# Three graph layers on 3125 nodes: ten products that nothing reads at the start, and two banks in turn for the first sums

### What is the reference?

```python
h  = x + L0(x)            # 64 edge types: mean over dst of (x[src] + rel_emb[type]) @ W_msg.T + b_msg,
x1 = layernorm(h)         #   plus x @ W_self.T + b_self
g  = swish(sage(x1, W1_l, W1_r, b1))     # sage(h) = mean over dst of h[src] @ W_l.T + b + h @ W_r.T
out = layernorm(x1 + sage(g, W2_l, W2_r, b2))
# 3125 nodes of 128 values, 53125 edges sorted by dst (both directions of 25000, and a loop at each node)
```

### Which lines change?

Ahead of the three products that open banks 6, 7 and 5, TensorE runs ten products of 128 by 512 into bank 6, and nothing reads what they leave. Chunks 0 to 3 add up in banks 4 and 6 in turn. A chunk of that stretch waits for the copy of the chunk two before it; chunk 1 waits until the nodes' own products have all been stored. The flag that starts a sum is set on a chunk's first product only, and no longer on the first product of its second part.

```diff
--- before.py
+++ after.py
@@ -77,6 +77,7 @@
 OWN = (7, 9, 11, 18)
 STORED = (15, 18, 19, 20)
 OWN_BANKS = (6, 7, 5)
+UNREAD = 10
 
 
 
@@ -180,7 +181,7 @@
 
 def summed_before(q):
 
-    return q - 1 if q <= EARLY else -1 if q == EARLY + 1 else q - 2
+    return q - 1 if q == EARLY else -1 if q in (0, 1, EARLY + 1) else q - 2
 
 
 def stored_in(slot):
@@ -316,6 +317,8 @@
         DEG = 7
 
         def sums_bank(q):
+            if q < POSTED:
+                return (4, 6)[q % 2]
             return 4 if q <= EARLY or slot_of(q) else 0
 
         TURN = 3
@@ -1021,15 +1024,17 @@
                         wait_copied(pe, READY[part])
                     if part == 0:
                         pe.wait_ge(x_hi, X_PIECES)
+                    elif at == 0 and q == 1:
+                        pe.wait_ge(own_stored, POSTED)
                     elif at == 0:
-                        pe.wait_ge(sum_ready, q)
+                        pe.wait_ge(sum_ready, summed_before(q) + 1)
                 for k in range(first, end):
                     b, which = products_of(part)[k]
                     if part == 0 and which:
                         pe.wait_ge(x_lo, low_piece(b) + 1)
                     last = nc.tensor.matmul(
                         ps[:, sums_bank(q), at:at + PART], table0[:, b, which, :],
-                        A[:, b, part * PART:(part + 1) * PART], start=k == 0,
+                        A[:, b, part * PART:(part + 1) * PART], start=k == at == 0,
                         stop=k + 1 == 2 * BLOCKS, skip_group_check=True)
                 if first < end == 2 * BLOCKS and at:
                     last.then_inc(agg_done, 1)
@@ -1143,6 +1148,12 @@
                                  iota[:, 0:CHUNK // PAIR, :], start=True, stop=False,
                                  skip_group_check=True).then_inc(opened, 1)
 
+            pe.wait_ge(constants, 2)
+
+            for _ in range(UNREAD):
+                nc.tensor.matmul(ps[:, OWN_BANKS[0], :], iota[:, 0:P // PAIR, :],
+                                 iota[:, 0:CHUNK // PAIR, :], start=True, stop=False,
+                                 skip_group_check=True)
             for bank in OWN_BANKS:
                 open_bank(bank)
             pe.wait_ge(cleared, 1)
```

### Where does the old version spend its time?

The page is one execution under the profiler, slowest core; times in us unless marked ns, Lnnn a source line. Parts: engine busy times, 40 slices in busy tenths (PEclk is TensorE's granted clock), DMA queues, the critical chain, the costliest instruction groups (busy, mean ns, idle before and its releaser), DMA issues.

```text
span 348.1 us, 9071 instructions
## 1 busy us (share of the span) xinstructions
PE 326.0 (94%) x3322; PEld 243.2 (70%) x3322; DVE 229.0 (66%) x592; ACT 176.7 (51%) x389; POOL 4.9 (1%) x18
## 2 busy tenths in 40 slices
PE   1689999999999999999999999999999999999990
PEld 0688799999999999999884654564564554554560
DVE  6989999999999999999337963303306315315404
ACT  3596787779779879779422431321332411220220
POOL 5000000000000000000000000000000000000000
PEclk9989999999999999999999999999999999999997
DMA  5702000000000000000200000000000011011011
GB/s 147 237 18 78 2 2 3 8 4 4 8 2 5 6 5 6 5 2 3 76 12 1 2 0 0 2 0 2 0 2 1 3 30 30 2 30 31 2 32 37
DMA packets 6957, 7.29 MB, mean 21 GB/s; under 512 B 653, under 2 KB 5888, under 8 KB 6912
## 3 DMA queue, kind: packets, MB, share of 16 engines
q1 hardware_dynamic: 6624, 6.25, 6.0%
q10 hardware_dynamic: 288, 0.43, 0.5%
HBM read 4.75 MB, written 1.60 MB: 18 GB/s over the span
## 4 chain that ended last, share of the span: by engine, by line
PE 87%; DVE 7%; ACT 1%; issue 1%; ACTq 0%; DVEq 0%
PE ps L1049 38%; PE ps L1030 18%; PE ps L975 18%; PE ps L1121 5%; PE ps L1131 3%; DVE hot L1286 2%; PE ps L1068 2%; DVE hot L1279 1%; PE ps L982 1%; DVE table L1296 1%; PE ps L992 1%; PE ps L1096 1%; ACT sum_first L828 1%; DVE table L1286 0%; PE ps L1012 0%
## 5 line engine op out<-in xcount | busy, mean ns | idle before, releaser
L1049 PE MATMUL ps<-counts,table 128*128 128x512 f16 (+1 forms) x736 | 135.2, 340 | 0.0
L910 ACT CAST counts<-ps 128x494 f32 x208 | 107.5, 576 | 33.5 <-PE ps L975 32.6
L1049 PEld LDWEIGHTS ps<-counts,table 128*128 128x128 f16 x736 | 60.6, 97 | 64.8 <-DVE table L1415 0.2
L1030 PE MATMUL ps<-counts,table 128*128 128x256 f16 x600 | 80.0, 271 | 1.0 <-ACT sum_first L828 0.8
L975 PE MATMUL ps<-hot 128*128 128x156 f16 (+1 forms) x592 | 67.7, 240 | 7.8 <-DVE hot L1286 7.6
L975 PEld LDWEIGHTS ps<-hot 128*128 128x128 f16 x592 | 53.1, 102 | 11.4 <-DVE hot L1286 9.6
L1286 DVE TENSOR_TENSOR hot<-iota,edges 128x1200 f16<-128x1200 f16 x74 | 57.3, 774 | 0.0
L1030 PEld LDWEIGHTS ps<-counts,table 128*128 128x128 f16 x600 | 52.0, 96 | 6.6 <-issue 1.3
L1279 DVE TENSOR_TENSOR hot<-iota,edge_rows 128x768 f16<-128x768 f16 x74 | 40.5, 548 | 3.1 <-PE ps L1012 2.7
L982 PE MATMUL ps<-window_hot,hot 128*128 128x19 f16 x296 | 42.5, 179 | 0.0
L851 ACT ACTIVATE scaled<-ps,rdeg 128x128 f32<-128x128 f32 (+1 forms) x75 | 21.7, 373 | 24.0 <-PE ps L1121 21.6
(11 more groups left out here) (149 smaller groups left out, 328.2 us busy)
## 6 DMA issues: line engine op xcount, KB each, us to landing
own_T<-x_turned SPq DMA_DIRECT2D x4, 256.0 KB, 2.6
table<-x_rows SPq DMA_DIRECT2D x1, 832.0 KB, 5.8
table<-x_rows SPq DMA_DIRECT2D x1, 768.0 KB, 4.2
out<-new_first SPq DMA_DIRECT2D x3, 256.0 KB
out<-hot SPq DMA_DIRECT2D x3, 256.0 KB, 2.3
sum_first<-x_turned SPq DMA_DIRECT2D x2, 256.0 KB, 4.4
counts<-counts SPq DMA_DIRECT2D x6, 53.0 KB
counts<-first_dst ACTq DMA_DIRECT2D x1, 208.0 KB, 3.6
```

What stands on the lines that cost most here:

```text
L910: nc.scalar.copy(A[:, HALVES[half], bass.ds(bases[group % 8], GROUP_W)], window(group, half)).then_inc(copied[half], 1)
L1030: last = nc.tensor.matmul(ps[:, sums_bank(q), at:at + PART], table0[:, b, which, :], A[:, b, part * PART:(part + 1) * PART], start=k == 0, ...
L1049: last = nc.tensor.matmul(ps[:, sums_bank(q), 0:nodes], table[:, b, which, :], A[:, b, at:at + nodes], start=b == which == 0, stop=b + 1 = ...
```

### How fast was the old version?

| | |
|---|---|
| time, median of 3 runs | 349.58 us (349.37 to 349.8) |
| profiled execution | 349.91 us, span 348.1 us |
| TensorE busy | 326.0 us (94%), 3322 products |
| VectorE busy | 229.0 us (66%) |
| ScalarE busy | 176.7 us (51%) |
| chain of work that ended last | TensorE 87%, VectorE 7%, ScalarE 1%, issue 1% |
| in that chain: aggregation after the build (line 1049) | 38% |
| aggregation in the build (line 1030) | 18% |
| counting (line 975) | 18% |

### What happened to the run time?

Change in run time: -0.4%.

The changed kernel takes 348.02 us, median of 6 runs (347.81 to 348.45), against 349.48 us for the kernel before, median of 6 runs (348.97 to 350.83). The ratio is 0.996, 95% interval 0.9947 to 0.9974: 1.46 us by the medians, and 0.9 to 1.9 us by the interval. The profiled execution took 348.10 us, with a span of 346.3 us.

A forecast was written before the change was run, and what follows sets the result against it. TensorE was taken to bound most of the span, with ScalarE setting the pace from its first copy until 24 us. Gains of 0.35 + 0.3 + 0.7 = about 1.35 us gave 348.2 us, range 347.1 to 349.5.

The forecast's parts named there:

- The banks: At the chunks' sums: two banks in turn remove TensorE's wait for the copy-out, 0.8 us over three chunks; counted 0.7 us.
- The first copy: At the first group: ten unread products leave TensorE at the higher clock, so first counts come about 0.35 us sooner.
- The slow clock at 20 to 24 us: ScalarE's idle time, 0.60 us at 24 to 26 us, comes from TensorE late by slow clock; 0.3 us counted as gain.
- The way to end slower: Slower, chance 0.09: warm TensorE idles more, clock falls later where products stand in line, costing about 1.5 us; 350.4 us.

### Why was the prediction right in the sum, and where its parts were off?

The prediction was 348.2 us, and the kernel takes 348.02 us; it forecast 1.35 us and 1.46 us came (349.48 less 348.02). The main cause is the wait for the sum just copied, which the two banks take away: the banks alone took 348.48 us against 349.47, 0.99 us less, and with that wait put back into the changed kernel the time was 349.02 us, 1.00 us more than without it. The rest, 0.3 to 0.5 us, comes with the ten products. Where a trace shows it, it is the head start of a TensorE that is at its upper clock for the first groups; not every execution has it.

**The banks: right in kind, too small.** The prediction said that TensorE no longer waits for a sum to be copied out, and counted 0.7 us from the 0.8 us that the waits listed over three chunks. Measured were 1.0 us: by the trace between the copies of chunk 0 and chunk 4, and by the times of both kernels named above. The term was mis-sized since it was read from TensorE's idle time, and that begins only at the modelled end of the last product. At chunk 1 the waits listed 0.24 us, whereas the first product came 0.76 us after the start of the copy, and 0.38 us after it without the wait. The product ahead of it, before and changed:

```profile
57.68 0.16 PE L1012 MATMUL ps<-next_node,table 128*128 128x1 f16 x1
```

```profile
56.77 0.16 PE L1015 MATMUL ps<-next_node,table 128*128 128x1 f16 x1
```

It is 0.16 us long in the trace, but the next one starts 0.02 us behind its start where nothing holds it (56.79 us). So its modelled length hides 0.14 us of the wait, and 0.24 and 0.14 make the 0.38 us. The Trainium skill, "Trainium Kernel Development and Optimization", section Performance Expectations, calls matmul busy time a bad metric for how close a kernel is to its roofline, "because matmuls are pipelined". The trace agrees that this busy time is no measure of what is left, by those 0.24 and 0.38 us. Also, the list is not of the waits that ended: its third, before chunk 5, remains (0.3 us), so that only 0.5 us of the 0.8 could go, and at chunks 2 and 4, at which it has nothing, the first product came 0.25 and 0.27 us sooner behind the copy. The four shifts together are 1.28 us, of which 1.0 us came through; what took the difference is open.

**The first copy: right, but not in every execution.** The prediction put the first counts 0.35 us sooner by a faster TensorE, and said that up to 24 us ScalarE can give back little more. In the changed kernel's trace ScalarE's first copy came at 12.00 us in place of 12.28. Against a kernel whose profile stands for a typical execution of before (six unread products behind groups 3 to 5 and none at the start: 349.52 us, no gain), the changed kernel's ScalarE is 0.31 us ahead at its first copy (12.31 to 12.00), 0.31 us at 20 us (20.07 to 19.76) and 0.42 us at chunk 0's copy (56.83 to 56.41). In the times the ten products are worth 0.42 us alone, 0.46 us on top of the banks, and 0.29 us against ten products of only two columns. The first of these has an interval that leaves out zero (ratio 0.9972 to 0.9995); the size is known to a few tenths and no better.

Two other kernels begin with the same ten products, one with nothing else changed and one with the banks and the old wait, and their traces show no head start: the granted clock was 0.50 from 12 to 14 us, against 0.99 in the changed kernel, the first copy came at 12.43 and 12.28 us, and chunk 0's copy at 56.90 and 56.77 us, as in the traces without ten full products (56.83 to 56.90 us, that of before left aside). Both executions took 349.56 us, 0.5 us over the medians of their kernels (349.05 and 349.02 us) and as long as that kernel with no gain. By these times most executions have the head start, which is inferred; seen in a trace it is only in the changed kernel and in the one with sixteen products. That it is TensorE's work, and not the mere issue of ten instructions, that brings it is likely and not shown: ten products of two columns left the first copy at 12.28 us, but so did ten full ones in one of these traces. The Trainium skill, "TensorE: Matmul & The Clock Gate", section What's actually happening, has TensorE throttled by default and released by activity. The trace agrees: the three opening products took 1.46 us at 4.33 us, 0.81 us behind ten of 512 columns, and 1.44 us behind ten of two.

**The slow clock at 20 to 24 us: this step failed.** The prediction took 0.3 us for ScalarE's idle time at 24 to 26 us, where TensorE was late from a granted clock of 0.54 and 0.61. In that one trace the loss was there: six unread products behind groups 3 to 5 held the clock at 1.00 and won 0.5 us against it by the end of group 8. But the kernel so changed took 349.52 us, no less than the 349.47 of before: the 0.3 us measured as nothing. The profiled execution of before was 0.44 us over the median of its runs, and the five other traces without a head start have ScalarE's copies of group 8 at 24.38 to 24.52 us, where that of before has them at 24.92. So the loss belonged to that execution and not to the kernel, as far as this can be inferred; no trace of an execution of before without the loss was taken. For the same reason the two profiles differ by 0.92 us at the start and the times by half of that.

**The way to end slower: half of it came.** The prediction feared that a faster TensorE would rest more and the clock fall again where products stand in line, at 1.5 us. The clock did fall again, to 0.50 from 14 to 20 us; but there ScalarE was busy without a break, and the cost was about 0.1 us: with sixteen products the clock stayed at 1.00 throughout the build, and yet the time was 348.11 us and chunk 0's copy 0.05 us later than with ten, after a first copy 0.12 us later.

So the sum came out near because 0.3 us too little at the banks stood against 0.3 us at the slow clock that was no gain at all. That the two cancel is luck.

### What carries over to other kernels?

Where one buffer makes an engine wait for a copy, the idle time in the list can be too low a price: add what the modelled end of the last product hides, and look also where nothing is listed. Here it was 0.38 us against 0.24 at one chunk, and 1.0 us against 0.5 in all. Unread products while TensorE has nothing to do brought here only what the next engine could take: with ScalarE busy without a break behind its first copy, sixteen products and a steady clock brought no more than ten (348.11 against 348.02 us). And when a term rests on where the clock fell in one profile, first see how that execution's own time stands to the median.

### What did the runs show of the hardware that was not expected?

The slow stretch of TensorE's clock moves between executions whose first groups run alike. In the kernel before the granted clock was 0.54 at 20 to 22 us; with the banks alone, which change no wait before 57 us, it was 0.73 at 18 to 20 us and 0.50 at 20 to 22. Of three kernels that begin with the same ten products, one still had 0.99 at 12 to 14 us and the two others 0.50. Nor does the busy time just before tell these cases apart: in the kernel before TensorE was busy 1.48 and 1.39 us of the two windows from 16 to 20 us, and the clock fell to its lower level of 1.2 GHz; with sixteen products it was busy 1.42 and 1.29 us there, and the clock stayed. The runs of the kernel before lie 1.02 us apart (349.13 to 350.15 in 29), as much as the larger part of the change is worth. The Trainium skill, "TensorE: Matmul & The Clock Gate", section What's actually happening, says that the number of slow products varies from run to run of one kernel. The traces agree, as far as kernels alike in their first groups can show it: the counts of 156 columns between 12.4 and 13.0 us take 0.29 to 0.32 us each in those two kernels, and 0.24 or 0.25 us in the one that kept its clock.

The column of the granted clock reads 1.00 in the kernel before at 14 to 16 us, where 25 products fill 1.96 us; at 24 to 26 us, also at 1.00, 32 fill 1.90 us. Its first product of 156 columns takes 0.31 us, against 0.24 us in the changed kernel, and both stand under 1.00. Ahead of the first change that a trace shows, the pace of the products is the better witness.
